# A selective-scan block with its front end rebuilt: skip term on TensorE, output turns behind the loop, and one GpSimd instruction of 2048 columns for the drive of a state index

**Profile.** One profiled execution on the slowest core, in us unless ns is written; L12 is line 12 of the kernel. 1 busy time (PEld: TensorE's weight loads), 2 busy tenths in 40 slices (PEclk: granted clock), 3 DMA queues, 4 the chain that ended last, 5 costly groups with the idle time before them and its releaser, 6 DMA issues. The chain is left out here.

```text
span 1553.6 us, 20021 instructions
## 1 busy us (share of the span) xinstructions
PE 1252.1 (81%) x7106; PEld 736.9 (47%) x7107; DVE 877.1 (56%) x1246; ACT 647.6 (42%) x1109; POOL 603.4 (39%) x366
## 2 busy tenths in 40 slices
PE   6571099688697784997789847999999999999998
PEld 2120077566576672443666623344445444544443
DVE  6733599589597686663465545655454335343222
ACT  4576199589496683253344333241112012101000
POOL 1136999588496652755787221000100010000000
PEclk9765599799798897898899968999999999999999
DMA  4000112022121107657556454221210030000000
GB/s 156 30 2 0 54 55 82 27 82 82 26 84 55 55 32 243 210 122 172 167 183 190 143 187 136 81 65 34 83 63 1 0 97 26 1 1 28 0 0 28
DMA packets 50590, 119.75 MB, mean 77 GB/s; under 512 B 8158, under 2 KB 9388, under 8 KB 48336
## 3 DMA queue, kind: packets, MB, share of 16 engines
q1 hardware_dynamic: 41504, 91.70, 18.1%
q0 software_dynamic: 9008, 27.02, 6.3%
HBM read 87.30 MB, written 31.40 MB: 76 GB/s over the span
## 5 line engine op out<-in xcount | busy, mean ns | idle before, releaser
L263 POOL TENSOR_TENSOR s_drive<-s_du,s_b_ring 128x1024 f32<-128x1024 f32 x128 | 299.1, 2369 | 79.6 <-DVE s_state L430 78.2
L430 DVE TENSOR_TENSOR_SCAN s_state<-scan_decay,s_drive 128x512 f32<-128x512 f32 x256 | 296.8, 1212 | 26.7 <-PE scan_turned L512 13.3
L512 PE MATMUL scan_turned<-s_ident,s_state 128*128 128x128 f32 x1024 | 178.7, 301 | 133.4 <-DVE s_state L430 71.8
L329 ACT ACTIVATE scan_decay<-s_delta,s_a_neg 128x512 f32<-128x512 f32 x256 | 199.2, 778 | 91.1 <-DVE s_state L430 70.0
L512 PEld LDWEIGHTS scan_turned<-s_ident,s_state 128*128 128x128 f32 x1024 | 121.5, 151 | 183.1 <-ACT s_zc L336 91.6
L336 ACT ACTIVATE s_zc<-scan_turned,s_c_col 128x512 f32<-128x512 f32 x256 | 196.5, 769 | 17.2 <-PE scan_turned L512 17.2
L1814 PE MATMUL ffn_g<-f_xt,f_wg 128*128 128x512 f16 x768 | 177.6, 381 | 12.3 <-DVE f_hid L1689 10.9
L1823 PE MATMUL ffn_out<-f_wo,f_h 128*128 128x512 f16 x768 | 175.6, 379 | 1.4 <-DVE f_wo L1619 1.4
L521 PE MATMUL scan_acc<-s_ident,s_zc 128*128 128x128 f32 x1024 | 167.6, 290 | 11.0 <-DVE s_sz L415 11.0
L1814 PE MATMUL ffn_u<-f_xt,f_wl 128*128 128x512 f16 x768 | 176.2, 379 | 0.0
L1689 DVE SCALAR_TENSOR_TENSOR f_hid<-ffn_u,f_sg 128x512 f32<-128x512 f32 x64 | 44.2, 691 | 226.8 <-PE ffn_u L1814 226.8
(11 more groups left out here) (202 smaller groups left out, 1628.7 us busy)
## 6 DMA issues: line engine op xcount, KB each, us to landing
s_b_ring<-b_rows_scratch SPq DMA_DIRECT2D x16, 1024.0 KB, 4.8
expert_out_scratch<-m_xs SPq DMA_DIRECT2D x39, 256.0 KB
m_raw_up<-w_up SPq DMA_DIRECT2D x10, 512.0 KB, 7.0
m_raw_dn<-w_down SPq DMA_DIRECT2D x10, 512.0 KB, 7.7
s_drive<-x SPq DMA_DIRECT2D x4, 1024.0 KB, 6.8
s_delta<-x SPq DMA_DIRECT2D x4, 1024.0 KB, 5.1
m_xs<-x_scratch SPq DMA_DIRECT2D x4, 1024.0 KB, 12.0
m_mix<-w_out POOLq DMA_DIRECT2D x8, 512.0 KB, 7.4
```

The source lines that it names most:

```text
L263: nc.gpsimd.tensor_tensor(drive[:, g % 2, e:e + 2, :], du[:, b, e:e + 2, :], b_ring[:, chunk % 2, row, :].unsqueeze(1).broadcast_to([P, 2, ...
L329: nc.scalar.activation(decay[k % 2][:], delta[:, b, e, :], ACT.Exp, scale=a_neg[:, e, n:n + 1]).then_inc(decay_done, 1)
L430: nc.vector.tensor_tensor_scan(state[:, g % 2, e, :], decay[k % 2][:], drive[:, g % 2, e, :], 0.0, ALU.mult, ALU.add)\
L512: mm = nc.tensor.transpose(dst[:, e * P:(e + 1) * P], state[:, g % 2, e, i * P:(i + 1) * P], ident[:])
```

**Old kernel.**

| | before |
|---|---|
| median of 3 runs | 1558.78 us (1557.79 to 1562.18) |
| the profiled execution, its time / its span | 1555.39 us / 1553.6 us |
| busy over the span: PE, DVE, ACT, POOL | 81%, 56%, 42%, 39% |
| 0 to 50 us, busy: PE, DVE, ACT, POOL | 35.78, 35.42, 22.21, 5.86 us |
| 100 to 140 us, busy: PE, DVE, ACT, POOL | 10.49, 20.07, 15.99, 29.14 us |
| 200 to 300 us, busy: PE, DVE, ACT, POOL | 83.08, 88.39, 88.15, 89.28 us |
| 300 to 400 us, busy: PE, DVE, ACT, POOL | 78.88, 78.07, 75.49, 74.27 us |
| end of the last tap on VectorE (start 67.04, 2.33 long) | 69.37 us |
| granted PE clock, 0 to 50 / 100 to 140 / 200 to 300 us | 0.90 / 0.55 / 0.96 of full speed |

**Task.**

```python
x = jnp.einsum('ed,bld->bel', in_proj_w, hidden_states)
u = jax.nn.silu(causal_conv(x, conv_w, taps=4) + conv_b[None, :, None])
x_dbl = jnp.einsum('ke,bel->bkl', x_proj_w, u)       # dt_lo (16), Bm (16), Cm (16)
delta = jax.nn.softplus(jnp.einsum('er,brl->bel', dt_proj_w, dt_lo) + dt_proj_b[None, :, None])
A = -jnp.exp(A_log)
# over the steps of L, for each channel e and state index n:
state = state * jnp.exp(delta * A) + (delta * u) * B
y = sum_over_n(state * C)
y = (y + D[None, :, None] * u) * jax.nn.silu(z)      # z = layernorm(x_in)
x1 = x_in + tanh(g_xattn[0]) * swapaxes(y, 1, 2)
```

**Patch.**

- Skip: the product D * u is added in PSUM by TensorE, one matmul for each channel tile with a diagonal matrix of D, inside the loop. The skip product of the gate, its buffer and its instructions on ScalarE and GpSimd go. u has a buffer of its own.
- Taps: the last tap is the scaled copy of the PSUM bank on ScalarE; VectorE adds the three others, reading PSUM. There are no padded columns.
- Delta: the bias of dt is a row of the weight matrix, against a row of ones. The relu goes from ScalarE to VectorE as a maximum on a PSUM bank, for which TensorE makes dt a second time. The sum, the copy of 1 + exp and du leave GpSimd: VectorE and ScalarE make them.
- Drive: one GpSimd instruction of 2048 columns for each state index, which waits for all four scans of index g - 2; each scan waits for a whole drive.
- Loop: six buffers (ZS) instead of four for the scaled states. The output turns and residual sums of all four sequences run behind the last scan, over four PSUM banks, and the stores of x1 too.

```diff
@@ -43,8 +43,9 @@
...
-    ZS = 4
-    YZ_AT, OUT_AT, X1_AT = 7, 8, 13
+    ZS = 6
+    YZ_AT, SKIP_AT = 7, 40
+    DK = DR + 1
...
@@ -69,28 +72,25 @@
...
-        u = du
         xs = drive
+        sp_w = drive
         sp_l = state
-        sp_r = b_ring
-        ctxs = zc[:].rearrange("p (r c) l -> p r c l", r=2)
-        ones_off = zc
-        u_d = x_pad[:].rearrange("p e l -> p (e l)")[:, 0:ET * L].rearrange("p (e l) -> p e l", e=ET)
+        ctxs = zc[:, 0:2 * CT].rearrange("p (r c) l -> p r c l", r=2)
         acc = [stack.enter_context(nc.psum_tensor(f"scan_acc{i}", [P, 512], F32)) for i in range(ET)]
         turned = [stack.enter_context(nc.psum_tensor(f"scan_turned{i}", [P, 512], F32)) for i in range(2)]
         decay = [stack.enter_context(nc.psum_tensor(f"scan_decay{i}", [P, 512], F32)) for i in range(2)]
+        out_bank = decay + turned
...
@@ -176,35 +179,20 @@
...
-                b, q = divmod(chunk - 2, NS // ROWS)
-                if b >= 0 and q == NS // ROWS - 1:
+                past = chunk - NS // ROWS - 1
+                if past >= 0 and past % (NS // ROWS) == 0:
+                    b = past // (NS // ROWS)
                     sp.wait_ge(decay_done, TILES * (b + 1))
-                    sp.dma_start(delta[:, b], x_rows(b)).then_inc(x_again, 16)
-                if b >= 1 and q == 1:
-                    sp.wait_ge(x1_done, LT * b)
-                    sp.dma_start(x1[b - 1].rearrange("(t p) d -> p t d", p=P), delta[:, b - 1]).then_inc(x1_out, 16)
+                    sp.dma_start(delta[:, b], x_rows(b)).then_inc(x_again[0], 16)
             sp.wait_ge(decay_done, TILES * B)
-            sp.dma_start(delta[:, B - 1], x_rows(B - 1)).then_inc(x_again, 16)
+            sp.dma_start(delta[:, B - 1], x_rows(B - 1)).then_inc(x_again[1], 16)
+            for b in range(B - 1):
+                sp.wait_ge(x1_done, LT * (b + 1))
+                sp.dma_start(x1[b].rearrange("(t p) d -> p t d", p=P), delta[:, b]).then_inc(x1_out, 16)
...
@@ -224,56 +214,30 @@
...
-            def skip_of(b):
-                pool.wait_ge(sz_done, LT * (b + 1))
-                for e in range(0, ET, 2):
-                    pool.wait_ge(u_d_done, ET * b + e + 2)
-                    nc.gpsimd.tensor_tensor(dusz[:, b, e:e + 2], u_d[:, e:e + 2], sz[:, b, e:e + 2], ALU.mult).then_inc(dusz_done, 1)
-
-            def sum_of(b):
-                for e in range(0, ET, 2):
-                    pool.wait_ge(ln_done, ET * b + e + 2)
-                    nc.gpsimd.tensor_tensor(sp_r[:, b % 2, e:e + 2], sp_r[:, b % 2, e:e + 2], sp_l[:, b % 2, e:e + 2], ALU.add)\
-                        .then_inc(sum_done, 1)
-
-            def du_of(b):
-                pool.wait_ge(delta_done, b + 1)
-                pool.wait_ge(xproj_done, b + 1)
-                pool.wait_ge(u_d_done, ET * (b + 1))
-                for e in range(0, ET, 2):
-                    nc.gpsimd.tensor_tensor(du[:, b, e:e + 2], delta[:, b, e:e + 2], u[:, b, e:e + 2], ALU.mult).then_inc(du_done, 1)
...
-            for b in range(B):
-                skip_of(b)
-                sum_of(b)
-                if b:
-                    du_of(b - 1)
-            du_of(B - 1)
-            pool.wait_ge(du_done, 2 * B)
             for g in range(B * NS):
                 b, n = divmod(g, NS)
                 chunk, row = divmod(g, ROWS)
                 if row == 0:
                     pool.wait_ge(rows_in[chunk % 2], 16 * (chunk // 2 + 1))
-                for e in range(0, ET, 2):
-                    if g >= 2:
-                        pool.wait_ge(scan_done, ET * (g - 2) + e + 2)
-                    nc.gpsimd.tensor_tensor(drive[:, g % 2, e:e + 2, :], du[:, b, e:e + 2, :],
-                                            b_ring[:, chunk % 2, row, :].unsqueeze(1).broadcast_to([P, 2, L]), ALU.mult)\
-                        .then_inc(drive_done, 2)
+                if n == 0:
+                    pool.wait_ge(du_done, b + 1)
+                if g < 2:
+                    pool.wait_ge(lost_done, B - 1 + g)
+                if g >= 2:
+                    pool.wait_ge(scan_done, ET * (g - 1))
+                nc.gpsimd.tensor_tensor(drive[:, g % 2], du[:, b], b_ring[:, chunk % 2, row, :].unsqueeze(1).broadcast_to([P, ET, L]),
+                                        ALU.mult).then_inc(drive_done, ET)
...
-            def pad_of(b, e):
+            def tap_of(b, e):
                 act.wait_ge(inproj_done, ET * b + e + 1)
-                if b:
-                    act.wait_ge(tap_added, TAPS * (ET * (b - 1) + e + 1))
-                nc.scalar.activation(x_pad[:, e, TAPS - 1:], acc[e][:], ACT.Copy).then_inc(x_pad_done, 1)
+                nc.scalar.activation(u[:, b, e, :], acc[e][:], ACT.Copy, scale=cols[:, 1 + TAPS, e:e + 1]).then_inc(tap_begun, 1)
...
@@ -284,48 +248,39 @@
...
-            def u_d_of(b):
-                if b:
-                    act.wait_ge(dusz_done, 2 * b)
-                else:
-                    act.wait_ge(tap_added, TAPS * ET * B)
-                act.wait_ge(u_done, ET * (b + 1))
-                for e in range(ET):
-                    nc.scalar.activation(u_d[:, e, :], u[:, b, e, :], ACT.Copy, scale=cols[:, 2, e:e + 1]).then_inc(u_d_done, 1)
-
-            def relu_of(b):
-                if b >= 2:
-                    act.wait_ge(delta_done, b - 1)
+                nc.scalar.activation(proj[:, b, :], turned[0][0:64, :], ACT.Identity, bias=one_row[:]).then_inc(proj_done, 1)
+
+            def c_of(b):
+                act.wait_ge(cT_done, b + 1)
+                nc.scalar.activation(c_col[:, b], turned[1][:, 0:LT * 64].rearrange("p (t c) -> p t c", t=LT)[:, :, 48:64],
+                                     ACT.Copy).then_inc(c_done, 1)
+
+            def abs_of(b):
                 for e in range(ET):
                     act.wait_ge(dt_done, ET * b + e + 1)
-                    nc.scalar.activation(delta[:, b, e, :], acc[e][:], ACT.Abs, bias=cols[:, 1, e:e + 1]).then_inc(relu_done, 1)
-                    nc.scalar.activation(sp_r[:, b % 2, e, :], acc[e][:], ACT.Relu, bias=cols[:, 1, e:e + 1]).then_inc(relu_done, 1)
-
-            def c_of(b):
-                act.wait_ge(cT_done, b + 1)
-                nc.scalar.activation(c_col[:, b], decay[b % 2][:, 0:LT * 64].rearrange("p (t c) -> p t c", t=LT)[:, :, 48:64],
-                                     ACT.Copy).then_inc(c_done, 1)
+                    nc.scalar.activation(delta[:, b, e, :], decay[e % 2][:], ACT.Abs).then_inc(abs_done, 1)
 
             def exp_of(b):
-                act.wait_ge(relu_done, 2 * ET * (b + 1))
+                act.wait_ge(abs_done, ET * (b + 1))
                 nc.scalar.activation(delta[:, b], delta[:, b], ACT.Exp, scale=-1.0).then_inc(exp_done, 1)
 
             def ln_of(b):
                 act.wait_ge(exp_done, b + 1)
                 if b >= 2:
-                    act.wait_ge(sum_done, 2 * (b - 1))
-                for e in range(ET):
-                    nc.scalar.activation(sp_l[:, b % 2, e, :], delta[:, b, e, :], ACT.Ln, bias=1.0).then_inc(ln_done, 1)
+                    act.wait_ge(lost_done, b - 1)
+                nc.scalar.activation(sp_w[:, b % 2], delta[:, b], ACT.Copy, bias=1.0).then_inc(w_done, 1)
+                if b >= 2:
+                    act.wait_ge(delta_done, b - 1)
+                nc.scalar.activation(sp_l[:, b % 2], delta[:, b], ACT.Ln, bias=1.0).then_inc(ln_done, 1)
...
@@ -333,39 +288,38 @@
...
+            for b in range(B):
                 for e in range(ET):
-                    if b < B:
-                        pad_of(b, e)
-                    if b:
-                        u_of(b - 1, e)
+                    tap_of(b, e)
+                    if e:
+                        u_of(b, e - 1)
+                    elif b:
+                        u_of(b - 1, ET - 1)
                 if b:
+                    proj_of(b - 1)
                     sz_of(b - 1)
-            proj_of(0)
-            u_d_of(0)
+                    c_of(b - 1)
+                    abs_of(b - 1)
+            u_of(B - 1, ET - 1)
+            proj_of(B - 1)
+            sz_of(B - 1)
+            c_of(B - 1)
+            for b in range(B - 1):
+                exp_of(b)
+            abs_of(B - 1)
+            exp_of(B - 1)
             for b in range(B):
-                if b + 1 < B:
-                    proj_of(b + 1)
-                relu_of(b)
-                c_of(b)
-                if b:
-                    ln_of(b - 1)
-                exp_of(b)
-                if b + 1 < B:
-                    u_d_of(b + 1)
-            ln_of(B - 1)
-            act.wait_ge(delta_done, B)
-            act.wait_ge(c_done, B)
+                ln_of(b)
...
@@ -374,6 +328,14 @@
...
+            def taps_of(b, e):
+                dve.wait_ge(tap_begun, ET * b + e + 1)
+                for k in range(1, TAPS):
+                    if k > 1:
+                        dve.wait_ge(tap_added, (TAPS - 1) * (ET * b + e) + k - 1)
```

(237 more changed lines are left out.)

45 lines of the change are left out of this document (14 added, 31 removed).

**Forecast.** The prediction took the scan block to be stretched by GpSimd's chain before the first scan and output turns in the loop: 1558.8 - 55 (front end) - 55 (scan) + 12 (end), about 1461 us, range 1440 to 1488 us.

**After the run.** The edit saved 5.8% of the run time.

| | before | changed |
|---|---|---|
| median (4 runs each) | 1558.28 us (1557.06 to 1562.18) | 1468.06 us (1464.23 to 1473.02) |
| ratio, 95% interval | | 0.9419 (0.9384 to 0.9453) |
| span of the profiled execution | 1553.6 us | 1467.9 us |
| first scan starts | 188.68 us | 148.31 us |
| first scan to end of last scan | 383.2 us | 324.3 us |

The four differences are -40.4, -58.9, +7.9 and +5.7 us, together the -85.7 us of the spans. (The medians differ by 90.2 us: the profiled execution of the kernel before was shorter than its median by 2.9 us, that of the changed kernel longer by 1.6 us.) The last difference lies in blocks that the change doesn't touch; in the seven profiles of this study that stretch took 961.2 to 968.7 us, so it is within their scatter.

The account below looks back on a forecast made before the run.

Parts of the forecast that it names:

- output turns in the loop: Scan loop: around each change of sequence only 7 scans run in 20 us while output turns hold the two banks; they leave.
- GpSimd in the front end's chain: Before the first scan: skip products, sums and du on GpSimd, waited for by ScalarE and VectorE; the change takes them off.
- the front end: Everything before the first scan: its start was forecast to move from 188.7 to near 133 us, minus 55 us.
- the loop: First to last scan: 383 us now, 305 us needed for 256 scans, plus sequence changes and skip matmuls: minus 55 us.
- the end of the block: Behind the last scan: sixteen output tiles and 4 MB of stores instead of four tiles, 12 us more.
- The drive of 2048 columns: GpSimd's wide drive in the loop: at most 4.74 us against 4.76 us for four scans, no cost but no slack.
- ScalarE's tail: Front end, after taps and statistics end at about 75 us: some 17 us of activations on ScalarE.
- The four deltas with their du: Front end on VectorE, GpSimd taken as idle: about 9.6 us for each sequence, 38 us in all.
- the first drive: GpSimd's drive before the first scan: 3 us added after the four deltas.
- three changes of sequence: In the loop: the 2.5 us product with the gate and catching up, 5 us three times.
- the skip matmuls: In the loop: 16 matmuls that add the skip product, 8 us.
- The rival, drives and scans in turn: Scan loop: drives alternate with scans instead of running beside them, 64 steps of 4.7 us more, 1762 us; slower given 0.03.

**Why the prediction was right.**

The change took the kernel from 1558.3 to 1468.1 us, ratio 0.942; 1461 us had been forecast, with a range of 1440 to 1488 us. Both mechanisms that the forecast named, output turns in the loop and GpSimd in the front end's chain, were found. That the total came within 7 us is in part luck: the front end gained 15 us less than forecast, and the loop and the end of the block came out 8 us better.

**Main cause: output turns in the scan loop.** Before, after each of the first three sequences, four output turns shared the two PSUM banks through which the states of the loop are turned. Each made VectorE wait 2.7 to 5.7 us for TensorE, two scans ran in between, and the loop of 256 scans took 383.2 us. With nothing changed but that the output turns, with their sums and stores, run behind the last scan, the loop took 316.0 us and the kernel 1499.8 us, against 1556.8 us of the kernel before in the same series: 57 of the 90 us. The forecast said so, from 7 scans in a 20 us stretch against 17 to 18 in a quiet one. That it is the two shared banks, as the forecast had it, and not the order in which VectorE waits for the turns, is argued: the run changed both.

**Second cause: the front end's chain through GpSimd.** The first scan came 40.4 us earlier. With the skip product alone left out of the kernel before it came 25.2 us earlier, at 163.5 us (the kernel took 1534.3 us); this took out GpSimd's product, for which ScalarE had waited 24.0 us, and ScalarE's copies for it, which were not tried apart. With the sum of the softplus also on VectorE the first scan came another 10.7 us earlier, at 152.8 us. Moving du gave about nothing: with du alone back on GpSimd the changed kernel took 1469.2 against 1468.1 us. The last 4.5 us are not assigned; the taps, ScalarE's wide logarithms and its five table loads of 1.28 us instead of eleven were not tried apart.

**The drive of 2048 columns** was forecast to cost nothing and to bring nothing. With two instructions of 1024 columns again the changed kernel took 1466.1 us. It saves 2 x 2.37 - 4.54 = 0.2 us of GpSimd for each state index, but GpSimd doesn't set the pace. In a quiet stretch of the changed kernel, 160 to 200 us, ScalarE was busy all 40.0 us, VectorE 39.2 and GpSimd 37.8, and a scan came every 1.18 us (24 in 28.4 us). GpSimd's one instruction stays inside four of these, 4.54 of 4.7 us.

**The step that was off: the front end, forecast at -55 us, measured -40.4.** Its main error is ScalarE's tail between the last statistics at 75 us and the first delta. It was put at 17 us, from activations alone, and took 31.8. ScalarE was busy for 22.2 us of it, so the list of activations was 5 us short, and nearly all of the other 9.6 us it waited for TensorE, which the sum had at nothing. ScalarE does all abs of the third sequence before the last u, waits 4.6 us for the projection of that u, and makes the exponentials of all sequences before the first logarithm. TensorE's clock has a part in that wait: the eight matmuls of a projection took 3.65 us one sequence earlier, at a granted clock of 1.00, and 5.91 us here, at 0.61. What another order of ScalarE's queue would give was not tried.

The four deltas with their du, put at 38 us, took 41.3 (106.99 to 148.31). A quiet one took 9.3 us, near the 9.6 of the forecast. But the forecast took GpSimd to be idle there, and its first two drives ran beside the last two deltas: one wide sum in each took 4.3 instead of 2.29 us. The same overlap hid the first drive, for which 3 us had been added and which cost none.

**The other terms** were near. The loop was put at 305 us of scans, 5 us for each of three changes of sequence and 8 us for the skip matmuls, together -55; measured -58.9. The changes took 5.3, 5.1 and 5.0 us, and VectorE's waits at the skip matmuls 8.6 us in all. That is about the difference between the changed kernel's loop, 324.3 us, and the 316.0 us of the kernel that only moved the output turns and has no such waits. With the drive in two instructions the loop still took 323.5 us; no run left the skip matmuls out alone. The scans themselves were put some 5 us too high. The end: +12 us forecast for sixteen output tiles and 4 MB of stores, measured +7.9. From the end of the last product with the gate the sixteen residual sums took 10.5 us, where four had taken 4.8, and the wait for the transfers behind the last one grew only from 8.2 to 10.4 us: the stores of the first sequences ran beside the sums. The untouched stages behind scattered by several us.

The rival, drives and scans in turn at 1762 us, didn't come: with two drive buffers GpSimd was at work for 37.8 us of a stretch of 40 in which VectorE scanned for 39.2.

**What to carry to other kernels.**

Occasional work that is waited for in its place in a loop near balance costs its whole round trip, not its busy time. Here four output turns after a sequence, whose residual sums take 0.75 us each, lengthened the loop by some 22 us (67 us for three sequences), while twelve more of them behind the loop lengthened the end by 8 to 9 us. A slow engine in a front end costs by the chain that waits for it. Moving its instructions paid where another engine's next work hung on them (skip product, sum), and not for du, where what VectorE gained it lost again in waits. When a tail is forecast, walk the queue in its order, with the waits, instead of adding lengths.

**What the runs showed of the hardware.**

GpSimd and VectorE kept each other out for whole instructions, where both of the VectorE instruction's inputs lay in SBUF. In the changed kernel, GpSimd's first two drives and the wide sums beside them:

```profile
128.09 4.51 POOL L230 TENSOR_TENSOR s_drive<-s_du,s_b_ring 128x2048 f32<-128x2048 f32 x1 [51.51 <-DVE s_delta L355]
139.41 4.50 POOL L230 TENSOR_TENSOR s_drive<-s_du,s_b_ring 128x2048 f32<-128x2048 f32 x1 [6.82 <-DVE s_delta L355]
```

```profile
130.41 4.33 DVE L363 TENSOR_TENSOR s_delta<-s_state,s_delta 128x2048 f32<-128x2048 f32 x1
...
141.77 4.30 DVE L363 TENSOR_TENSOR s_delta<-s_state,s_delta 128x2048 f32<-128x2048 f32 x1
```

Both sums end 2.14 and 2.16 us after the drive beside them, about the length of one alone (2.29): they waited it out. In the run with du on GpSimd it was the other way too: du began 0.17 us after a wide VectorE instruction with two SBUF inputs had begun and took 6.51 instead of 4.49 us, while the VectorE one kept its 2.28. Instructions with one input in PSUM were hardly touched or not at all: the four maxima took 2.48 us beside du as without it, and drives beside scans 4.54 us on average against 4.50. The Trainium skill, "SBUF — State Buffer", section "Who interferes with whom", states this rule: a VectorE instruction with two SBUF inputs contends with a GpSimd instruction that reads SBUF, their shared ports are an exclusive lock, and the order of issue decides who waits. The trace agrees in both orders: 4.33 instead of 2.29 us for the VectorE sum, 6.51 instead of 4.49 us for GpSimd's du. The Trainium skill, "GPSIMD Engine Reference", section "Elementwise — side-by-side cycle accounting", gives 4497 ns on GpSimd and 2293 ns on VectorE for a `tensor_tensor` of 2048 float32 columns. The traces agree: 4.49 to 4.51 us and 2.29 us.

A change of sequence also costs clock. In the changed kernel the granted clock was 1.00 of full speed from 224 to 234 us. Then TensorE waited 3.65 us for the product with the gate, and from 238 to 243 us the granted clock was 0.50: four transposes took 1.06 us instead of 0.60. In the kernel before the granted clock was 0.70 in the stretch from 300 to 320 us, where the output turns stood; it was 1.00 in that stretch once they were moved.
